# Reports from blocks of 14 scatter steps instead of 28, and a layer's bias added to the residual in an earlier group

## The chip, the core and the metric

The kernel runs on one core of a Trainium2 chip. A core has five engines with queues of their own: TensorE (PE in the profile, with PEld for its weight loads), VectorE (DVE), ScalarE (ACT), GpSimd (POOL) and SyncE (SP, which here only issues DMAs). They meet through semaphores: an instruction can wait until a semaphore has a value, and DMAs raise one when they land. The metric is the device time of one execution in microseconds (us).

## The reference

Four graph layers over 3125 nodes with 256 features and 50,000 edges sorted by destination, each added to its input and normalised:

```python
edge_index = jnp.stack([src, dst])
x = _layernorm(x + _L0_gnn_ref(x, edge_index, edge_weight, L0_gnn_weight, L0_gnn_bias), axis=-1)
x = _layernorm(x + _L1_gnn_ref(x, src, dst, edge_weight, L1_gnn_W, L1_gnn_b), axis=-1)
x = _layernorm(x + _L2_gnn_ref(x, src, dst, edge_weight, ...), axis=-1)
x = _layernorm(x + _L3_gnn_ref(x, src, dst, ...), axis=-1)
```

The first layer (L0) is the one that the change touches. It multiplies by a weight matrix, sums over the edges and adds a bias:

```python
support = x @ weight
messages = edge_weight[:, None] * support[col]
output = jax.ops.segment_sum(messages, row, num_segments=N)
return output + bias          # and then x + output, normalised
```

There `row` is `src` and `col` is `dst`. The second and third layers sum over the same edges, the fourth takes maxima over neighbours.

## The kernel before

The nodes are padded to 25 tiles of 128. The edges become a dense matrix A of 3200 x 3200 numbers in HBM (`adjacency`), whose rows are destinations, and the sums of the first three layers are matrix products with it.

**The scatter.** The edges go in 392 steps of 128. PE and DVE find for each edge its place in A and the sum of the weights that fall on it; GpSimd then writes one step with one indirect DMA (`scatter`, L599). Since the edges are sorted by destination, later steps write later rows of A. The steps stand in `BLOCKS` = 14 blocks of `CB` = 28. Ahead of a block GpSimd loads a number that says which tiles of A must have been zeroed (`zeroed`, L744) and waits for them. Five steps into the next block it waits until all DMAs of the block before have landed, on a semaphore of that block, and raises `blocks_done` (`block_done`, L749). Behind the scatter stand the 392 indirect DMAs of `leave_edges` (L653 to L658), which prepare the list for the fourth layer.

**The first layer's groups.** The 25 row tiles of A are taken in six groups (`GROUPS0`): tiles 0 to 4, 5 to 9, 10 to 14, 15 to 19, 20 to 22 and 23 to 24. For a group SP first waits until `blocks_done` has the number of blocks that reach into it, counted on the chip from the smallest destination of each block (`need`, L472 and L473), and then loads the tiles chunk by chunk, five column chunks of 640 each (L478), into a ring of five. ACT makes the high part of each tile (L1461) and of the features (L1462), DVE the low part (`split0`, L983), and PE multiplies the parts (L1749 to L1753). When a chunk's products are complete, DVE adds them to what the earlier groups gave (`add_group`, L975). In a group's loop over chunks DVE splits two tiles, adds the chunk before, and splits the rest.

**The end of the layer.** In the last group each chunk is finished as well: PE multiplies by the weights (`dense0`, L1762), DVE adds the residual `XA` to the product (`take`, L1049), then the bias over five tiles at once (`sum_layer`, L1073), then come statistics (L1024, L1030), a square root on ACT, and the scaling into `XB` (L1042). Three of the five chunks are finished inside the last group's loop, two at the start of the second layer, between its splits (L1004).

Of the kernel before, what the change touches and what calls it, by code (L numbers as in the profile page):

```python
# [28 lines left out]
VIEW = WIDE + 2  # L29
BLOCKS, RUN = 14, 14  # L30
BATCHES = BLOCKS * RUN
# [43 lines left out]
def build(nc, src_steps, dst_steps, w_steps, src_flat, dst_flat, w_flat, x, W0, b0, W1L, b1L, eps, W1, b1, g1, be1,  # L75
# [11 lines left out]
    with ExitStack() as ctx:  # L87
# [212 lines left out]
        slow_read, slow_max, slow_set = sem("slow_read"), sem("slow_max"), sem("slow_set")  # L300
        scattered = [sem(f"scattered{b}") for b in range(BLOCKS)]
        slow_in, slow = sem("slow_in"), sem("slow")
        small_ready, key_ready = sem("small_ready"), sem("key_ready")
        hi_ready, split_ready, lo_ready = sem("hi_ready"), sem("split_ready"), sem("lo_ready")
        blocks_done, need_ready, y0_out = sem("blocks_done"), sem("need_ready"), sem("y0_out")
        reach_ready, flag_ready = sem("reach_ready"), sem("flag_ready")
        a_in = [sem(f"a_in{j}") for j in range(GT)]
# [250 lines left out]
        def _(pool):  # L558
# [36 lines left out]
            def scatter(t):  # L595

                if t % GROUP == 0:
                    pool.wait_ge(placed, t // GROUP + 1)
                pool.indirect_dma_start(out=A, out_offset=bass.IndirectOffsetOnAxis(ap=place_i[:, t:t + 1], axis=0),  # L599
                                        in_=total[:, t:t + 1], in_offset=None).then_inc(scattered[t // CB], 16)  # L600

            def scatter_serially():
# [5 lines left out]
                def step(t, b, i):  # L608
# [23 lines left out]
                    while n:  # L632
# [12 lines left out]
                    pool.indirect_dma_start(out=A, out_offset=bass.IndirectOffsetOnAxis(ap=one_i[:, 0:1], axis=0),  # L645
                                            in_=one[:, 1:2], in_offset=None, compute_op=ALU.add).then_inc(scattered[b], 16)
                    hold(pool, "pool", scattered[b], 16 * i + 16)

# [100 lines left out]
            def block_done(b):  # L749
                pool.wait_ge(scattered[b], 16 * CB)  # L750
                pool.sem_inc(blocks_done, 1)
# [23 lines left out]
        def _(v):  # L775
# [287 lines left out]
            def take_layer(c, layer, y=tmp):  # L1063
                dst = lambda j: y[:, j, :]
                if layer == 0:
                    take(c, "L0", tile(XA, c), dst)
                else:
                    take(c, "L1", lambda j: rows["b1L"][0][:, :], dst)

            def sum_layer(ch, c, layer, y=tmp):  # L1070
                flat_y = y[:, :, :].rearrange("p t d -> p (t d)")
                if layer == 0:
                    ch.link(v.tensor_tensor(y[:, :, :], y[:, :, :], row_group("b0"), ALU.add))  # L1073
                else:
                    ch.link(v.scalar_tensor_tensor(out=flat_y, in0=flat_y, scalar=0.0, in1=tiles(XB, c).rearrange("p t d -> p (t d)"),
                                                   op0=ALU.max, op1=ALU.add))
                statistics(ch, lambda j: y[:, j, :])
# [15 lines left out]
            for g in range(len(GROUPS0)):  # L1093
                for c in range(NG):

                    ahead = 2 if c else 0
                    split0(g, c, GROUPS0[g][:ahead])
                    if before_this is not None:
                        add_group(*before_this)
                    split0(g, c, GROUPS0[g][ahead:])  # L1100
                    before_this = (g, c)
                    if g == len(GROUPS0) - 1 and c >= 2:
                        take_layer(c - 2, 0)
                        sum_layer(straight(), c - 2, 0)
                        reciprocals(straight(), ln("L0", c - 2))
                        norm_layer(c - 2, 0)
# [900 lines left out]
```

## Time and profile before

| What | us |
|---|---|
| three timed runs, median (lowest to highest) | 2505.34 (2504.49 to 2506.42) |
| the profiled execution | 2512.55 |
| its span, from the first to the last instruction | 2511.0 |
| PE busy | 2043.8 (81%) |
| DVE busy | 1641.4 (65%) |
| POOL busy | 1468.3 (58%) |
| ACT busy | 687.8 (27%) |

The profile is of one execution; times in it count from the span's start. It shows which engine was busy when, what each instruction waited for, and how long DMAs took to land. The shares are means over all layers, so a change in one stage has to be read from that stage's rows.

### The profile page before, as it was taken

What the parts mean: (1) busy time and instruction counts of PE and PEld (TensorE: products, weight loads), DVE (VectorE), ACT (ScalarE), POOL (GpSimd) and SP (SyncE); (2) the same over time, 40 slices, a digit from 0 to 9 for tenths busy, and PEclk for the clock granted to TensorE, in tenths of its full rate; (3) what the DMA queues carried; (4) which work ended last, traced back from release to release, by engine and by line L of the source; (5) the groups of instructions that cost most, each with busy time, mean ns of one, the idle gap of its engine ahead of it and who ended that gap; (6) DMA issues with size and microseconds to landing.
All of it is one profiled execution on the core that took longest, in us unless ns stands there. A gap on an engine that the chain in (4) does not pass through costs nothing. (4 is left out here: it accounts for less than half of the span.)

```text
span 2511.0 us, 35717 instructions
## 1 busy us (share of the span) xinstructions
PE 2043.8 (81%) x12221; PEld 1542.7 (61%) x12221; DVE 1641.4 (65%) x3099; ACT 687.8 (27%) x1395; POOL 1468.3 (58%) x1439
## 2 busy tenths in 40 slices
PE   2979799174689999799987798778998888999994
PEld 1867699174588998788875554336654464544353
DVE  8999855143674445633345369995489974589776
ACT  0000055043145453445544332221210012010015
POOL 2777777777777777773037745774567323467111
PEclk9595599587899999899988899999999998999997
DMA  8770066043245554455540346985567533467302
GB/s 330 279 225 2 15 175 168 11 132 105 53 122 142 138 151 114 124 136 154 144 126 22 111 172 227 328 313 184 189 235 268 182 104 125 165 229 253 126 26 68
DMA packets 168079, 387.58 MB, mean 154 GB/s; under 512 B 50269, under 2 KB 74951, under 8 KB 164716
## 3 DMA queue, kind: packets, MB, share of 16 engines
q1 hardware_dynamic: 114764, 320.30, 39.1%
q0 software_dynamic: 53152, 65.14, 9.5%
q8 instruction: 97, 1.59, 0.3%
q14 instruction: 66, 0.54, 0.1%
HBM read 256.02 MB, written 129.29 MB: 153 GB/s over the span
## 5 line engine op out<-in xcount | busy, mean ns | idle before, releaser
L1876 PE MATMUL bank<-o_ring,h_parts 128*128 128x392 bf16 x3600 | 668.8, 333 | 75.2 <-DVE XA L1221 44.1
L1876 PEld LDWEIGHTS bank<-o_ring,h_parts 128*128 128x128 bf16 x3600 | 330.8, 99 | 389.1 <-issue 99.7
L683 POOL DMA_INDIRECT rings<-pool_in,list_src x408 | 402.9, 987 | 284.5 <-DVE rings L1233 166.4
L1221 DVE TENSOR_TENSOR XA<-bank,XA 128x784 f32<-128x784 f32 x480 | 461.3, 968 | 119.3 <-PE bank L1876 118.7
L658 POOL DMA_INDIRECT places_and_list<-il_val,il_idx x392 | 438.3, 1118 | 135.3 <-issue 130.0
L599 POOL DMA_INDIRECT adjacency<-total,place_i x392 | 400.6, 1022 | 146.5 <-issue 118.2
L1004 DVE TENSOR_TENSOR lo_ring<-a_ring,hi_ring 128x640 fp32r<-128x640 f32 x250 | 204.2, 826 | 261.8 <-ACT x_hi_ring L1435 256.7
L1724 PE MATMUL bank<-hi_ring,x_hi_ring 128*128 128x320 f32 x1000 | 235.3, 317 | 27.8 <-DVE lo_ring L1004 23.4
L1429 ACT ACTIVATE hi_ring<-a_ring 128x640 fp32r<-128x640 f32 x250 | 184.3, 737 | 219.8 <-DMA a_ring<-adjacency 199.7
L1726 PE MATMUL bank<-lo_ring,x_hi_ring 128*128 128x320 f32 x1000 | 232.2, 314 | 0.0
L1728 PE MATMUL bank<-hi_ring,x_lo 128*128 128x320 f32 x1000 | 231.7, 314 | 0.0
L1461 ACT ACTIVATE hi_ring<-a_ring 128x640 fp32r<-128x640 f32 x125 | 92.0, 736 | 505.3 <-DMA a_ring<-adjacency 505.2
L877 DVE TENSOR_SCALAR same_key<-bank,keyE 128x384 bf16<-128x384 f32 x392 | 215.6, 609 | 8.4 <-PE bank L1659 7.9
L1749 PE MATMUL bank<-hi_ring,x_hi_ring 128*128 128x320 f32 x500 | 119.5, 321 | 123.6 <-DVE lo_ring L983 121.8
L1233 DVE SCALAR_TENSOR_TENSOR rings<-rings,seg 128x256 f32<-128x256 f32 x408 | 194.6, 477 | 27.2 <-DMA rings<-pool_in,list_src 8.8
L983 DVE TENSOR_TENSOR lo_ring<-a_ring,hi_ring 128x640 fp32r<-128x640 f32 x125 | 101.3, 824 | 165.9 <-ACT x_hi_ring L1462 164.1
L1659 PE MATMUL bank<-ident,keyE 128*128 128x128 f32 x784 | 188.4, 386 | 11.2 <-DVE w_before L868 6.4
L1724 PEld LDWEIGHTS bank<-hi_ring,x_hi_ring 128*128 128x128 f32 x1000 | 170.7, 193 | 33.0 <-DVE x_lo L1015 18.6
L1556 ACT ACTIVATE h_parts<-h_rest 128x256 bf16<-128x256 f32 x75 | 30.8, 416 | 536.9 <-DVE h_rest L1253 536.9
L704 POOL DMA_INDIRECT a_ring<-running_max,end_row x75 | 71.7, 955 | 173.8 <-PE bank L1944 159.3
L1726 PEld LDWEIGHTS bank<-lo_ring,x_hi_ring 128*128 128x128 f32 x1000 | 171.4, 192 | 0.0
L1728 PEld LDWEIGHTS bank<-hi_ring,x_lo 128*128 128x128 f32 x1000 | 171.2, 192 | 0.0
(281 smaller groups left out, 2974.7 us busy)
## 6 DMA issues: line engine op xcount, KB each, us to landing
a_ring<-adjacency SPq DMA_DIRECT2D x375, 320.0 KB
running_max<-rings SPq DMA_DIRECT2D x102, 512.0 KB, 3.4
adjacency<-AT SPq DMA_DIRECT2D x25, 1600.0 KB, 6.4
o_ring<-picks SPq DMA_DIRECT2D x50, 784.0 KB, 5.7
o_ring<-places SPq DMA_DIRECT2D x25, 784.0 KB, 5.9
picks<-o_ring SPq DMA_DIRECT2D x25, 784.0 KB, 5.1
rings<-pool_in,list_src POOLq DMA_INDIRECT x408, 4.2
pool_in<-AT SPq DMA_DIRECT2D x10, 640.0 KB, 3.3
```

The source lines that it names most:

```text
L599: pool.indirect_dma_start(out=A, out_offset=bass.IndirectOffsetOnAxis(ap=place_i[:, t:t + 1], axis=0), in_=total[:, t:t + 1], in_offset=No ...
L658: pool.indirect_dma_start(out=IL, out_offset=bass.IndirectOffsetOnAxis(ap=il_idx[:, t:t + 1], axis=0), in_=il_val[:, t:t + 1], in_offset=N ...
L683: pool.indirect_dma_start(out=g_ring[:, u, :], out_offset=None, in_=H[l], in_offset=bass.IndirectOffsetOnAxis(ap=list_src[:, t:t + 1], axis=0)
L877: v.tensor_scalar(same_key[:, t % EQS, :], key_rows[i % 2][:, u * P:(u + 3) * P], key[:, t:t + 1], None, ALU.is_equal).then_inc(eq_ready, 1)
L1004: v.tensor_tensor(lo_ring[:, j, :], a_ring[:, j, :], hi_ring[:, j, :].bitcast(F32), ALU.subtract).then_inc(split_ready, 1)
L1221: v.tensor_tensor(run, got, run, ALU.max).then_inc(chunk_free, 1)
L1233: v.scalar_tensor_tensor(out=s_ring[:, u, :], in0=s_ring[:, (u - 1) % RING, :], scalar=seg[:, r:r + 1], in1=g_ring[:, u, :], op0=ALU.min, ...
L1659: last = pe.transpose(key_rows[i % 2][:, u * P:(u + 1) * P], keyE[:, c].to_broadcast([P, P]), ident[:, :])
L1724: pe.matmul(bank[2 * f + o][:, 0:PIECE], x_hi, a_hi[o], start=first, stop=False)
L1726: pe.matmul(bank[2 * f + o][:, 0:PIECE], x_hi, a_lo[o], start=False, stop=False)
L1728: last = pe.matmul(bank[2 * f + o][:, 0:PIECE], x_lo, a_hi[o], start=False, stop=final)
L1876: last = pe.matmul(out[o], h_parts[:, m % H_SLOTS, part, f * P:(f + 1) * P], o_ring[:, m % O_SLOTS, cols[o]], start=l < 2 and part == 0 an ...
```

## The change

The scatter's 392 steps stand in 28 blocks of 14 instead of 14 blocks of 28. The 28 blocks share four semaphores in turn: a block's report waits until the semaphore counts its own steps and those of all blocks that used it before. A new semaphore `x_bias` and five new adds on DVE write the residual plus the first layer's bias into `XB`, one chunk at a time, in the loop of the third group (`g == 2`). The take at the layer's end adds `XB` instead of `XA`, and the add of the bias behind it is gone.

```diff
-BLOCKS, RUN = 14, 14
+BLOCKS, RUN = 28, 7
+S_TURNS = 4
...
-        scattered = [sem(f"scattered{b}") for b in range(BLOCKS)]
+        scattered = [sem(f"scattered{b}") for b in range(S_TURNS)]
...
+        x_bias = sem("x_bias")
...
                 pool.indirect_dma_start(out=A, out_offset=bass.IndirectOffsetOnAxis(ap=place_i[:, t:t + 1], axis=0),
-                                        in_=total[:, t:t + 1], in_offset=None).then_inc(scattered[t // CB], 16)
+                                        in_=total[:, t:t + 1], in_offset=None).then_inc(scattered[t // CB % S_TURNS], 16)
...
             def block_done(b):
-                pool.wait_ge(scattered[b], 16 * CB)
+                pool.wait_ge(scattered[b % S_TURNS], 16 * CB * (b // S_TURNS + 1))
                 pool.sem_inc(blocks_done, 1)
...
                 if layer == 0:
-                    take(c, "L0", tile(XA, c), dst)
+                    v.wait_ge(x_bias, c + 1)
+                    take(c, "L0", tile(XB, c), dst)
...
-                if layer == 0:
-                    ch.link(v.tensor_tensor(y[:, :, :], y[:, :, :], row_group("b0"), ALU.add))
-                else:
+                if layer:
                     ch.link(v.scalar_tensor_tensor(out=flat_y, in0=flat_y, scalar=0.0, in1=tiles(XB, c).rearrange("p t d -> p (t d)"),
                                                    op0=ALU.max, op1=ALU.add))
...
                     before_this = (g, c)
+                    if g == 2:
+
+                        v.tensor_tensor(tiles(XB, c), tiles(XA, c), row_group("b0"), ALU.add).then_inc(x_bias, 1)
                     if g == len(GROUPS0) - 1 and c >= 2:
                         take_layer(c - 2, 0)
```

On GpSimd's queue, the end of the scatter before: the last block and the first DMAs of `leave_edges`. A wait for `scattered` is a report; it holds what stands behind it.

```order
L746 TENSOR_LOAD reach_i
L746 ISA x2
L599 DMA adjacency<-total,place_i 10291200x1 [waits tiles_zero]
L599 DMA adjacency<-total,place_i 10291200x1 x3
L599 DMA adjacency<-total,place_i 10291200x1 [waits placed]
L599 DMA adjacency<-total,place_i 10291200x1 [waits scattered12]
L599 DMA adjacency<-total,place_i 10291200x1 x6
L599 DMA adjacency<-total,place_i 10291200x1 [waits placed]
L599 DMA adjacency<-total,place_i 10291200x1 x7
L599 DMA adjacency<-total,place_i 10291200x1 [waits placed]
L599 DMA adjacency<-total,place_i 10291200x1 x7
L658 DMA places_and_list<-il_val,il_idx 84610x1 [waits scattered13,left_ready,il_zeroed]
```

The same place of the change, from the report of the 26th block on; its lines are three further down in the file.

```order
L602 DMA adjacency<-total,place_i 10291200x1 [waits scattered1]
L602 DMA adjacency<-total,place_i 10291200x1 x6
L602 DMA adjacency<-total,place_i 10291200x1 [waits placed]
L602 DMA adjacency<-total,place_i 10291200x1
L749 TENSOR_LOAD reach_i
L749 ISA x2
L602 DMA adjacency<-total,place_i 10291200x1 [waits tiles_zero]
L602 DMA adjacency<-total,place_i 10291200x1 x4
L602 DMA adjacency<-total,place_i 10291200x1 [waits scattered2]
L602 DMA adjacency<-total,place_i 10291200x1 [waits placed]
L602 DMA adjacency<-total,place_i 10291200x1 x7
L661 DMA places_and_list<-il_val,il_idx 84610x1 [waits scattered3,left_ready,il_zeroed]
```

Behind the last load of `reach_i` there are now 14 steps instead of 28, and the last report ahead of the end (`scattered2`, of the 27th block) covers 378 steps instead of 364.

On DVE in the first layer's last group before, the end of one chunk and the start of the next chunk's splits:

```order
L1049 TENSOR_TENSOR tmp<-bank,XA 128x256 [waits z_ready] x5
L1073 TENSOR_TENSOR tmp<-tmp,row_b_105 128x1280 [waits z_free]
L1024 BN_STATS stats<-tmp 128x6 [waits dve]
L1024 BN_STATS stats<-tmp 128x6 x4
L1030 BN_AGGR mv<-stats 128x2 [waits dve]
```

The same place of the change:

```order
L1052 TENSOR_TENSOR tmp<-bank,XB 128x256 [waits x_bias,z_ready]
L1052 TENSOR_TENSOR tmp<-bank,XB 128x256 [waits z_ready] x4
L1027 BN_STATS stats<-tmp 128x6 [waits z_free]
L1027 BN_STATS stats<-tmp 128x6 x4
L1033 BN_AGGR mv<-stats 128x2 [waits dve]
```

And on DVE in the change's third group, first and second chunk, where L978 and L986 are L975 and L983 of before:

```order
L986 TENSOR_TENSOR lo_ring<-a_ring,hi_ring 128x640 [waits hi_ready] x5
L1106 TENSOR_TENSOR XB<-XA,row_b_105 128x1280
L986 TENSOR_TENSOR lo_ring<-a_ring,hi_ring 128x640 [waits hi_ready] x2
L978 TENSOR_TENSOR AT<-bank,AT 128x320 [waits y0_out,a_used]
L978 TENSOR_TENSOR AT<-bank,AT 128x320 [waits y0_out] x3
L986 TENSOR_TENSOR lo_ring<-a_ring,hi_ring 128x640 [waits hi_ready] x3
L1106 TENSOR_TENSOR XB<-XA,row_b_105 128x1280
```

The add over 1280 columns has moved from behind the takes to between a chunk's last split and the next chunk's first.

## Rows read from the trace of the kernel before

**Rows 1.** The page's busy tenths in 40 slices of 62.8 us, PE.

```profile
PE   2979799174689999799987798778998888999994
```

**Rows 2.** PE's timeline: start us, us, engine, line, [idle before <-releaser]; two groups' first matmuls.

```profile
513.47 0.87 PE L1749 MATMUL bank<-hi_ring,x_hi_ring 128*128 128x320 f32 x2 [64.33 <-DVE lo_ring L983]
...
594.22 0.87 PE L1749 MATMUL bank<-hi_ring,x_hi_ring 128*128 128x320 f32 x2 [34.90 <-DVE lo_ring L983]
```

**Rows 3.** SP's timeline, the loads of the fourth and fifth groups.

```profile
508.32 8.80 SPq L478 DMA_DIRECT2D a_ring<-adjacency  x6
...
587.93 28.06 SPq L478 DMA_DIRECT2D a_ring<-adjacency  x16
```

**Rows 4.** The scatter's line, L599: durations in ns, idle time before it, landing.

```profile
L599 POOL DMA_INDIRECT adjacency<-total,place_i x392: 954/959/1960, 59.9 to 582.4; - x196
...
  DMA adjacency<-total,place_i: 4.2, 2
...
DMA to landing us min/median/max: 2.1/2.1/5.4
```

**Rows 5.** GpSimd's timeline: steps 321, 335, 377 and 391.

```profile
488.38 0.96 POOL L599 DMA_INDIRECT adjacency<-total,place_i  x1 [0.30 <-issue]
...
506.07 0.96 POOL L599 DMA_INDIRECT adjacency<-total,place_i  x1 [0.30 <-issue]
...
564.69 0.96 POOL L599 DMA_INDIRECT adjacency<-total,place_i  x1 [0.30 <-issue]
...
582.37 0.96 POOL L599 DMA_INDIRECT adjacency<-total,place_i  x1 [0.30 <-issue]
```

**Rows 6.** DVE's timeline: one add of the bias, and what follows it.

```profile
658.23 1.49 DVE L1073 TENSOR_TENSOR tmp<-tmp,row_b 128x1280 f32<-128x1280 f32 x1
659.76 0.43 DVE L1024 BATCH_NORM_STATS2 stats<-tmp 128x6 f32<-128x256 f32 x1
```

**Rows 7.** GpSimd's timeline beside the five adds of the bias.

```profile
642.98 1.19 POOL L658 DMA_INDIRECT places_and_list<-il_val,il_idx  x1 [0.30 <-issue]
...
658.59 1.97 POOL L658 DMA_INDIRECT places_and_list<-il_val,il_idx  x1 [0.30 <-issue]
...
674.97 1.67 POOL L658 DMA_INDIRECT places_and_list<-il_val,il_idx  x1 [0.30 <-issue]
...
712.27 1.42 POOL L658 DMA_INDIRECT places_and_list<-il_val,il_idx  x1 [0.30 <-issue]
...
725.65 1.82 POOL L658 DMA_INDIRECT places_and_list<-il_val,il_idx  x1 [0.30 <-issue]
```

**Rows 8.** GpSimd's timeline, the scatter's pause in the early stretch.

```profile
176.28 0.96 POOL L599 DMA_INDIRECT adjacency<-total,place_i  x1 [3.94 <-DMA adjacency<-total,place_i]
```

**Rows 9.** Timelines of GpSimd and DVE: the reduction over partitions and its first reader.

```profile
35.51 0.68 POOL L590 PARTITION_ALL_REDUCE reach_all<-reach  x1 [16.42 <-DVE reach L829]
...
36.77 0.16 DVE L842 TENSOR_SCALAR reach<-reach_all 1x14 f32<-1x14 f32 x1
```

**Rows 10.** PE's timeline in the first layer's last group.

```profile
653.10 4.41 PE L1762 MATMUL bank<-W0s,AT 128*128 128x256 f32 x12 [6.73 <-DVE tmp L1049]
...
668.22 5.37 PE L1762 MATMUL bank<-W0s,AT 128*128 128x256 f32 x12 [5.46 <-DVE tmp L1049]
...
684.35 5.49 PE L1762 MATMUL bank<-W0s,AT 128*128 128x256 f32 x12 [5.52 <-DVE tmp L1049]
```

**Rows 11.** PE's timeline at the start of the second layer.

```profile
698.35 0.53 PE L1724 MATMUL bank<-hi_ring,x_hi_ring 128*128 128x320 f32 x2 [0.95 <-issue]
...
722.46 0.87 PE L1724 MATMUL bank<-hi_ring,x_hi_ring 128*128 128x320 f32 x2 [6.28 <-DVE lo_ring L1004]
...
734.85 0.53 PE L1724 MATMUL bank<-hi_ring,x_hi_ring 128*128 128x320 f32 x2 [0.87 <-DVE lo_ring L1004]
```

**Rows 12.** GpSimd's timeline, the end of the list's preparation.

```profile
1160.54 0.56 POOL L667 DMA_DIRECT2D idx_f<-places_and_list  x1
1287.92 0.55 POOL L669 DMA_DIRECT2D places<-idx_b  x1 [126.81 <-DVE idx_b L930]
```

More of the change, by code:

```diff
@@ L645, in step @@
                     pool.indirect_dma_start(out=A, out_offset=bass.IndirectOffsetOnAxis(ap=one_i[:, 0:1], axis=0),
-                                            in_=one[:, 1:2], in_offset=None, compute_op=ALU.add).then_inc(scattered[b], 16)
-                    hold(pool, "pool", scattered[b], 16 * i + 16)
+                                            in_=one[:, 1:2], in_offset=None, compute_op=ALU.add).then_inc(scattered[b % S_TURNS], 16)
+                    hold(pool, "pool", scattered[b % S_TURNS], 16 * i + 16 + 16 * CB * (b // S_TURNS))
                 for b in range(BLOCKS):
```

## The prediction

> **What bounds the kernel now.** I read the views in this order: the page's busy slices, PE's timeline, the queue of SP, the scatter's own line, and then DVE against PE at the end of the first layer. In the page's slices PE has two troughs before the middle of the program, at about 440 to 500 us and 560 to 600 us [rows 1]. PE's timeline gives their sizes: the first matmul of the fourth group of the first layer stood idle for 64.33 us and the first of the fifth group for 34.90 us [rows 2]. Both are put down to DVE, but DVE had nothing to split: the loads themselves came late. On SP's queue the fourth group's first load goes out at 508.32 and the fifth's at 587.93, each some 5 to 6 us ahead of its matmul [rows 3]. What SP waited for is the scatter on GpSimd, which runs from 59.9 to 582.4 us without a pause [rows 4]: step 335, the last that the fourth group asks for, was issued at 506.07, 2.25 us before the load, and the very last step, 391, at 582.37, 5.56 us before it [rows 3, 5]. So from 449 us to about 600 us the first layer runs at the scatter's pace, and what counts is how many steps a group must wait for.
>
> How many that is I count from the destination numbers that the reference draws. The six groups reach 79, 160, 240, 319, 368 and 392 steps far. In blocks of 28 they wait for 84, 168, 252, 336, 392 and 392 steps; in blocks of 14 for 84, 168, 252, 322, 378 and 392. The first three and the last don't change, the fourth and the fifth wait for 14 steps less.
>
> **The change part by part.** *The fourth group.* It can start at the landing of step 321 (issued at 488.38) in place of step 335: 506.07 - 488.38 = 17.7 us earlier [rows 5]. By itself this gives nothing, because the group then ends earlier and PE waits longer for the fifth.
>
> *The fifth group.* This one is on the path. It waited for the very last step; now it waits for step 377, the 14th before the last, issued at 564.69, 17.68 us before step 391 [rows 5]. The last step's landing took 5.56 us up to the load, the median step 2.1 [rows 3, 4], so with 2.25 us the load leaves at 566.9 in place of 587.9: **21.0 us earlier**. Bounds: 17.7 (if step 377 also lands late) and 21.0. What is late next? The sixth group still needs step 391. Its first load is the 16th from 587.93 and leaves at 587.93 + 28.06 - 0.33 = 615.7 [rows 3], so 594.7 in the new order before anything else shifts; step 391 lands at 587.9. While the fifth group runs beside the last 14 steps these go slower: a step takes 1.26 us alone, but the 70 steps from 488.38 to 582.37, of which about half lay beside the fourth group, took 1.34 [rows 5]. With 0.17 us more on each of 14 steps that is 2.4 us, so 590.3. The sixth group's cover is 4.4 us, and I cost its wait at nothing.
>
> *The scatter itself gets later*, and every microsecond of it comes off the 21.0. Three things delay it. First, the five adds of the bias now stand in the third group (about 400 to 449 us), beside steps 253 to 290. Before, the same instruction, 1.49 us long, ran beside the list's indirect DMAs, of the same kind as the scatter's with its median of 0.96 us; beside the five adds they took 1.19, 1.97, 1.67, 1.42 and 1.82 us [rows 4, 6, 7]. The mean excess is 0.65 us, five of them **3.3 us**; bounds 5 x 0.23 = 1.2 and 5 x 1.01 = 5.1. The Trainium skill (SBUF — State Buffer, section "SBUF: two separate sides") says that a DVE operation with two SBUF inputs and a GpSimd operation that reads SBUF exclude each other for the whole instruction. The rows agree in kind: every one of the five steps is longer. Were a step held up for an add's full length, as that page has it, the five would cost up to 5 x 1.49 = 7.5 us (an estimate from the page's rule), and the gain would be 4.2 us smaller than the sum below.
>
> Second, GpSimd waits for each block's landing five steps into the next, so there are 14 waits more. If the landing takes longer than the steps already queued, the engine runs dry. That happened once, for 3.94 us at 176.28 [rows 8]; all the scatter's idle time for its own landings is 4.2 us in 2 places [rows 4], so twelve of the thirteen waits inside the scatter cost nothing, since a landing of 2.1 us hides behind five steps of 1.26. The one that cost stood where weights and fills are loaded. Of the added waits three (steps 13, 41, 69) fall in that early stretch. Bounds 0 and 3 x 3.64 = 10.9 us (3.94 less the usual 0.30); I take **1.5**, near nothing, because two of the three old ones there cost nothing either. Third, the reduction over partitions that precedes the first step handles 57 columns instead of 29. It took 0.68 us and ended 0.58 us before its reader began [rows 9]. Twice as long would show by 0.1; with small DVE operations of double width I take **0.2**, bounds 0 and 0.7. In sum the scatter is 5.0 us later, bounds 1.2 and 16.7.
>
> *The bias leaves the end of the layer.* There stood five adds of 1.49 us, with the hand-over 1.52 us from one start to the next (658.23 to 659.76) [rows 6]. Three are inside the last group, where DVE adds, takes the products, normalises and only then splits for the next: PE stands idle there for 6.73, 5.46 and 5.52 us, waiting for DVE each time [rows 10], so all three come off: 4.6 us. The wait for the bias that is added in front of each take is long met. The fourth and fifth stand at the start of the second layer, ahead of splits for which PE waits 6.28 and 0.87 us [rows 11]: they give 1.5 and at most 0.9. **7.0 us** in all; bounds 0 (another wait takes the add's place each time) and 7.6. The add's own 1.49 us in the third group costs DVE nothing: it lies ahead of the trough of 64.33 us.
>
> *Behind it.* The second and third layers are a sequence of PE, DVE and ACT that can move forward as a whole. GpSimd's list comes 392 DMAs after the scatter; it ends at 1160.54 + 0.56 and then waits 126.81 us for DVE [rows 12]. It ends some 7 us later and is asked for some 23 us earlier: the cover falls to about 97 us and holds.
>
> The sum: 21.0 - 5.0 + 7.0 = **23.0 us**. The profiled execution took 2512.55 us (span 2511.0, and 1.55 outside), so 2489.5 for a profiled execution. The timed runs have a median of 2505.34, 7.2 below the profiled one; the stretches are the same, so 2505.34 - 23.0 = **2482.3 us**.
>
> **The rivals.** *The scatter's delays eat more* (gain 6 to 16, time 2489 to 2499). The same mechanism as above at its upper bounds: adds at 5.1 and early waits at 8 or more make the scatter 14 us later, gain 21.0 - 14 + 7.0 = 14, 2491. For it speaks the stall of 3.94 in the early stretch, against it that it was alone.
>
> *The landing of the last step decides* (gain about 17 to 20). If the tail of 14 steps loses more than 6.8 us beside the fifth group (2.4 expected and the cover of 4.4), the sixth group waits. For that a step would have to take 1.26 + 6.8/14 = 1.75 us on average, and the 70 steps took 1.34 [rows 5]; where it happens, it takes 3 to 6 us from the gain, 2485 to 2488.
>
> *The saved time is given back* (within 5 us of before). The list on GpSimd would have to be what the third layer's end waits for. Its cover of 126.81 us speaks against it; I see no other place that does not move along.
>
> *Slower.* Each report makes GpSimd's queue stand until the block has landed. If every one of the 14 added waits cost what the one at 176.28 cost, the scatter would end 14 x 3.64 = 51 us later: 2505.3 + 51 + 3.5 - 28 = 2532. It turns slower from a mean of (28.0 - 3.5)/14 = 1.75 us on each added wait. Against it: twelve of thirteen cost nothing.
>
> *The change does not report earlier.* If the counts of steps above were wrong and the fifth group still waited for all 392, only the bias would be left: 7.0 - 3.5 = 3.5 us gain, 2502.
>
> **How the numbers follow.** Forecast (gain 17 to 28, the sixth group's wait included): 0.72. Larger delays of the scatter: 0.14. Given back: 0.05. Slower: 0.05. No earlier report: 0.04. What a measurement can tell is about 0.2%, 5 us, so faster holds the first two and a little: 0.87; same 0.08; slower 0.05. The range from 2476 (the favourable bounds, 21.0 - 1.2 + 7.6 = 27.4, and 2 us for the timed runs' own spread of 2504.49 to 2506.42) to 2494 (gain 11: most of the larger delays) leaves out about 2 in 10.
>
> **What would show it.** In the changed profile the first loads of the fourth and fifth groups on SP's queue at about 495.5 and 572, PE's first matmul of the fifth group at about 578 in place of 594.22, and the sixth group's loads following without a pause. GpSimd's scatter should end at about 590 with its steps beside the bias adds at 1.2 to 2.0 us; a second or third pause like the one at 176.28 would mean the larger delays. DVE's statistics should stand right behind the fifth take, and PE's idle time there should be near 5.2, 3.9 and 4.0 us. It would be wrong if the first load of the fifth group came later than 580, or if the second layer's first matmul, now at 698.35 [rows 11] and by the sum at about 678, were earlier by less than 15 us.

## The result, and the profile after

| | before | changed |
|---|---|---|
| timed beside each other, median | 2505.88 (4 runs, 2504.49 to 2512.66) | 2482.43 (4 runs, 2474.63 to 2486.83) |
| once more, in a later set | 2505.50 (9 runs) | 2482.28 (5 runs) |
| profiled execution | 2512.55 | 2486.83 |
| its span | 2511.0 | 2485.3 |

The change makes the kernel faster, by 23.4 us between the medians: the ratio is 0.990 with a 95% interval of 0.988 to 0.992, and 0.9904 (0.9888 to 0.992) in the second measurement. The forecast was 2482.3.

PE's timeline of the changed kernel, first matmuls of the fourth and fifth groups, beside [rows 2]:

```profile
499.37 0.87 PE L1754 MATMUL bank<-hi_ring,x_hi_ring 128*128 128x320 f32 x2 [48.69 <-DVE lo_ring L986]
...
575.57 0.87 PE L1754 MATMUL bank<-hi_ring,x_hi_ring 128*128 128x320 f32 x2 [29.36 <-DVE lo_ring L986]
```

The fourth begins 14.1 us earlier and the fifth 18.65. SP's queue shows the loads that they waited for (the fourth's first, the fifth's first, and the sixth's first, which in the kernel before left at 615.67):

```profile
493.77 2.23 SPq L481 DMA_DIRECT2D a_ring<-adjacency  x5
...
570.23 57.57 SPq L481 DMA_DIRECT2D a_ring<-adjacency  x25
...
600.49 0.33 SPq L481 DMA_DIRECT2D a_ring<-adjacency  x1
```

Against [rows 3] the fourth's comes 14.55 us earlier, the fifth's 17.7 and the sixth's 15.2. The scatter on GpSimd, as [rows 4, 5] had it: steps 321, 377 and 391, the first DMA of the list behind them, and then the line's own view:

```profile
491.52 0.96 POOL L602 DMA_INDIRECT adjacency<-total,place_i  x1 [0.30 <-issue]
...
567.98 0.96 POOL L602 DMA_INDIRECT adjacency<-total,place_i  x1 [0.30 <-issue]
...
587.13 0.96 POOL L602 DMA_INDIRECT adjacency<-total,place_i  x1 [0.30 <-issue]
594.09 0.96 POOL L661 DMA_INDIRECT places_and_list<-il_val,il_idx  x1 [6.00 <-DMA adjacency<-total,place_i]
```

```profile
L602 POOL DMA_INDIRECT adjacency<-total,place_i x392: 954/958/2238, 60.1 to 587.1; - x196
...
  DMA adjacency<-total,place_i: 4.9, 5
```

The fifth group's load leaves 570.23 - 567.98 = 2.25 us behind step 377: it waits for that step and no longer for the last one, which is issued 19 us later. The scatter is 3.3 us late at step 377 and 4.8 at the last. Its waits for its own landings are 4.9 us in all, hardly more than the 4.2 of before, with one pause at the same place as [rows 8]:

```profile
176.24 0.96 POOL L602 DMA_INDIRECT adjacency<-total,place_i  x1 [3.73 <-DMA adjacency<-total,place_i]
```

On DVE the statistics now stand right behind the fifth take, where [rows 6] had the add between them, and PE waits less at the layer's end and in the second layer than in [rows 10, 11]:

```profile
625.85 0.42 DVE L1052 TENSOR_TENSOR tmp<-bank,XB 128x256 f32<-128x256 f32 x1 [0.48 <-PE bank L1767]
626.42 0.43 DVE L1027 BATCH_NORM_STATS2 stats<-tmp 128x6 f32<-128x256 f32 x1
```

```profile
636.19 4.92 PE L1767 MATMUL bank<-W0s,AT 128*128 128x256 f32 x12 [5.26 <-DVE tmp L1052]
...
650.41 4.54 PE L1767 MATMUL bank<-W0s,AT 128*128 128x256 f32 x12 [4.06 <-DVE tmp L1052]
...
664.18 4.54 PE L1767 MATMUL bank<-W0s,AT 128*128 128x256 f32 x12 [3.98 <-DVE tmp L1052]
...
677.23 0.53 PE L1729 MATMUL bank<-hi_ring,x_hi_ring 128*128 128x320 f32 x2 [0.95 <-issue]
...
701.86 0.87 PE L1729 MATMUL bank<-hi_ring,x_hi_ring 128*128 128x320 f32 x2 [5.26 <-DVE lo_ring L1007]
```

The second layer begins at 677.23 in place of 698.35, 21.1 us earlier. GpSimd's list still has cover; its view beside [rows 12]:

```profile
1164.58 0.56 POOL L670 DMA_DIRECT2D idx_f<-places_and_list  x1
1266.50 0.54 POOL L672 DMA_DIRECT2D places<-idx_b  x1 [101.36 <-DVE idx_b L933]
```

Between the fifth group and the second layer something came and went that the forecast did not have. These are the sums over two stretches in which PE has the same work, first from the fifth group's first matmul to the sixth group's second chunk, then from there to the second layer. A line has the stretch, its length, the busy time and the instructions of PE, PEld, DVE, ACT and POOL, PE's granted clock (its mean over the stretch, as a share of full speed), the DMA share and GB/s. The kernel before:

```profile
594.22:625.27 31.05, 28.45 (x180) 28.22 (x181) 20.16 (x36) 17.18 (x34) 24.34 (x23) 0.94 0.62 163
...
625.27:698.35 73.08, 50.90 (x230) 42.94 (x231) 45.33 (x109) 12.17 (x27) 56.31 (x56) 0.84 0.18 46
```

and the changed one:

```profile
575.57:611.37 35.80, 30.35 (x180) 29.32 (x181) 20.21 (x36) 16.99 (x34) 23.40 (x23) 0.91 0.62 145
...
611.37:677.23 65.86, 48.10 (x231) 40.69 (x231) 41.07 (x106) 12.04 (x27) 50.62 (x51) 0.90 0.21 51
```

The first stretch is 4.75 us longer: PE is idle for 5.45 us instead of 2.60, and busy 1.90 longer at a lower granted clock. The second is 7.22 shorter: 4.4 us less idle time, which is the bias (moved alone it gives 4.62, below), and 2.8 us less busy time for the same matmuls, at a granted clock of 0.90 instead of 0.84. So 18.65 - 4.75 + 7.22 = 21.1.

PE's waits in the first stretch, the kernel before and then the changed one:

```profile
625.27 0.62 PE L1749 MATMUL bank<-hi_ring,x_hi_ring 128*128 128x320 f32 x2 [2.60 <-DVE lo_ring L983]
```

```profile
593.99 0.54 PE L1754 MATMUL bank<-hi_ring,x_hi_ring 128*128 128x320 f32 x2 [0.82 <-DVE lo_ring L986]
...
598.02 0.56 PE L1754 MATMUL bank<-hi_ring,x_hi_ring 128*128 128x320 f32 x2 [2.04 <-DVE lo_ring L986]
...
611.37 0.53 PE L1754 MATMUL bank<-hi_ring,x_hi_ring 128*128 128x320 f32 x2 [2.60 <-DVE lo_ring L986]
```

The wait of 2.60 is in both; the two inside the fifth group are new. DVE had nothing to split there, because ACT, the first reader of a loaded tile, waited for loads. The fifth group's tiles that were loaded around the scatter's end came late:

```profile
591.94 0.74 ACT L1466 ACTIVATE hi_ring<-a_ring 128x640 fp32r<-128x640 f32 x1 [2.99 <-DMA a_ring<-adjacency]
...
596.07 0.74 ACT L1466 ACTIVATE hi_ring<-a_ring 128x640 fp32r<-128x640 f32 x1 [3.09 <-DMA a_ring<-adjacency]
```

The second of these loads left at 587.92, 0.8 us behind the scatter's last step, and ACT had it 8.15 us later. The experiments below show that this goes with the scatter's end and not with the time or the tile. In seven of the kernels (the change in both its profiles, the blocks alone, the twenty adds, the bias in the fifth group, the leads of one and of ten steps) the fifth group's loads run beside the last step, which is issued anywhere from 581.9 to 616.9. In each of them a load that left within 3 us of that step took 7.1 to 8.6 us until ACT, waiting for it, read it, and PE waited 1.6 to 3.5 us inside the fifth group. In six others (the kernel before, the bias alone, and four with blocks of 8) no load is in flight then; there none that ACT waited for took more than 5.5 us, and PE has no such wait. (The kernel with seven groups has the sixth group's loads in that place, and one of them took 6.9 us.)

### The profile page after: what moved, and what is told of

Its sections match the earlier page's. It is cut to its first block and busy times, and to the rows that moved or that the text cites. A ratio compares the mean times of both kernels' runs of the same rounds, so it can differ in the third digit from the quotient of the medians.

```text
span 2485.3 us, 35787 instructions
## 1 busy us (share of the span) xinstructions
PE 2047.0 (82%) x12221; PEld 1546.2 (62%) x12221; DVE 1641.6 (66%) x3099; ACT 686.9 (28%) x1395; POOL 1470.5 (59%) x1439
## 5 line engine op out<-in xcount | busy, mean ns | idle before, releaser
L1664 PE MATMUL bank<-ident,keyE 128*128 128x128 f32 x784 | 193.8, 396 | 11.4 <-DVE w_before L871 6.6
L986 DVE TENSOR_TENSOR lo_ring<-a_ring,hi_ring 128x640 fp32r<-128x640 f32 x125 | 101.4, 824 | 142.4 <-ACT x_hi_ring L1467 140.0
```

The source lines that it names most:

```text
L1664: last = pe.transpose(key_rows[i % 2][:, u * P:(u + 1) * P], keyE[:, c].to_broadcast([P, P]), ident[:, :])
```

## The experiments

Each time stands beside a median of the kernel before on the same chip; the ratio is the comparison. The sets ran on different chips, so two kernels of different sets are best compared by their gains.

**The two halves.** Only the blocks (`BLOCKS, RUN = 28, 7` and the four semaphores; bias as before):

> Only the 28 blocks on four semaphores; the bias stays at the layer's end on DVE, as before. Theory (the sum's first term, less the part of the scatter's delay that is not the adds): the fifth group's first load leaves 18 to 20 us earlier than 587.9, at 568 to 570, and nothing at the layer's end changes, so the whole gains 18 to 20 us over before, 2486 to 2488. PE's idle times at the layer's end stay near 6.7, 5.5 and 5.5 us. Rival 1 (the early waits for landings cost): two or more pauses of some 4 us ahead of step 84, the gain at most 15 us. Rival 2 (most of the gain is the bias): at most 10 us. Rival 3 (given back): less than 5 us. The scatter's step 291, at 450.51 before and 453.65 in the change, tells the adds' own price: 451.5 to 452 if the five adds cost about 1.9 us, 450.5 if they make the whole 3.1 us.

Only the bias (the new add under `if g == 2`, takes from `XB`; 14 blocks of 28 as before):

> Only the bias is moved to the third group; the scatter reports by 14 blocks of 28 as before, so the fifth group waits for the last step. Theory: the adds make the scatter 1.9 to 3.3 us later, all of which shows in the fifth group's first load (590 to 591 in place of 587.9), and the layer's end gives 7.0 us: 4 to 5 us faster than before, 2501 to 2502. Rival 1 (another wait takes the add's place at the layer's end): 2 to 3 us slower than before, 2508. Rival 2 (an add beside a scatter step costs nothing): 7 us faster, 2499. If the two halves of the change add up, this gain and that of the blocks alone sum to the whole change's 23.4 us.

The blocks alone took 2488.92 us beside 2506.72 (ratio 0.992, 0.9907 to 0.9934), 17.8 less; the bias alone 2500.64 (0.9964, 0.995 to 0.9979), 6.1 less. The sum, 23.9, is the whole change's 23.4 within the error (each interval reaches some 3.5 us to either side). PE's timelines, first of the blocks, then of the bias: the fifth group's start, one wait at the layer's end, the second layer's start.

```profile
574.22 0.87 PE L1752 MATMUL bank<-hi_ring,x_hi_ring 128*128 128x320 f32 x2 [30.98 <-DVE lo_ring L986]
...
637.33 4.39 PE L1765 MATMUL bank<-W0s,AT 128*128 128x256 f32 x12 [6.74 <-DVE tmp L1052]
...
682.56 0.53 PE L1727 MATMUL bank<-hi_ring,x_hi_ring 128*128 128x320 f32 x2 [0.95 <-issue]
```

```profile
594.21 0.88 PE L1752 MATMUL bank<-hi_ring,x_hi_ring 128*128 128x320 f32 x2 [34.11 <-DVE lo_ring L984]
...
653.76 4.64 PE L1765 MATMUL bank<-W0s,AT 128*128 128x256 f32 x12 [5.22 <-DVE tmp L1050]
...
694.32 0.53 PE L1727 MATMUL bank<-hi_ring,x_hi_ring 128*128 128x320 f32 x2 [0.96 <-issue]
```

With the blocks alone the fifth group starts 20.0 us earlier, but the second layer only 15.8: the 4.2 us are lost behind the scatter's end, as in the whole change (2.1 of them are idle time of PE, in one wait at 594.57). With the bias alone the fifth group starts when it did (594.21 against 594.22), so the adds did not make it 1.9 to 3.3 us late as expected, which is what rival 2 had, and the layer's end gives its share. Its sums over the stretch from the sixth group's second chunk to the second layer:

```profile
625.91:694.32 68.41, 50.85 (x230) 43.59 (x231) 40.83 (x106) 12.02 (x26) 52.57 (x53) 0.85 0.19 49
```

PE's busy time is that of before (50.90), and its idle time 17.56 instead of 22.18: 4.62 us for three adds.

**What an add costs the scatter.** `for _ in range(3)` ahead of the add in the third group, and each waits for the one before:

> As the change, but each of the five adds in the third group is done four times, one behind the other (15 adds of 1.49 us more, with the same result), to measure what an add costs the scatter beside it. DVE itself has the time: the trough behind the third group is 48.7 us long. Theory (an add holds up the step beside it by a part of its length, 0.38 us as the change's own steps say: 3.1 less 1.3 us by five adds): the scatter 5.7 us later, the fifth group's first load at 576 in place of 570.2, 2488. Rival 1 (the prediction's 0.65 us): 9.8 us later, 2492. Rival 2 (the step waits for the add's full 1.49 us): 22 us later, 2505. Rival 3 (no contact; the scatter's delay in the change is something else): no change, 2482.

2487.52 beside 2506.72 (0.9922, 0.9909 to 0.9935): a gain of 19.2 us, 4 less than the change's. Steps 252 and 291 on GpSimd bound the stretch of the adds; with none of them there (the blocks alone) and with twenty:

```profile
398.31 0.96 POOL L602 DMA_INDIRECT adjacency<-total,place_i  x1 [0.30 <-issue]
...
452.12 0.96 POOL L602 DMA_INDIRECT adjacency<-total,place_i  x1 [0.30 <-issue]
```

```profile
398.14 1.32 POOL L602 DMA_INDIRECT adjacency<-total,place_i  x1 [0.31 <-issue]
...
459.87 1.22 POOL L602 DMA_INDIRECT adjacency<-total,place_i  x1 [0.30 <-issue]
```

53.81 against 61.73 us: 7.9 us for twenty adds, 0.40 each. It is one profile against one, in a stretch that varies by up to 3.4 us between profiles with five adds (next experiment), so the price may lie anywhere from 0.2 to 0.6. The theory's 0.38 fits; 0.65 and the full 1.49 would have been 13 and 30 us. The twenty adds stand in chains of four, one directly behind the other. Inside a chain steps went on, most of them at 1.22 us in place of 0.96, and no add was longer than 1.49 us.

**The bias elsewhere.** `if g == 4` in place of `if g == 2`, so in the fifth group:

> As the change, but the five adds of the bias stand in the fifth group instead of the third, where only one or two of them still run beside the scatter. Theory (the adds cost the scatter 0.35 us each and DVE nothing): the fifth group's first load leaves 1.5 to 2 us earlier, at 568.4, and DVE, which idles 2 us and more in each chunk there, hides them: 2480 to 2481. Rival 1 (in the fifth group DVE is on the path, since PE waits for its splits there twice, 0.82 and 2.04 us): 3 to 5 us slower than the change, 2485 to 2487. Rival 2 (no contact between adds and scatter): 2482.

2485.25 beside 2509.41 (0.9906, 0.9891 to 0.9921): the change's ratio. The theory fell: the scatter was not earlier (step 377 at 568.43; 567.98 in the change). Without any add steps 252 to 291 still took 54.8 us, and the early pause was 0.95 longer. The eight profiles with five adds in that stretch (the lead of one step, which has pauses of its own there, left out) took 53.4 to 56.8 us for it (mean 55.0), the four without 53.4 to 54.8 (53.9): the adds' 1.1 us are not larger than what it varies by.

**Finer blocks.** `BLOCKS, RUN = 49, 4`:

> As the change, but 49 blocks of 8 steps: the fifth group waits for step 367 in place of 377, the fourth for step 319 in place of 321, and there are 21 reports more. Theory (the last landing decides from here on): the fifth group's first load leaves 10 steps of 1.26 us earlier, at about 557.6 in place of 570.2, but the sixth group's loads, which followed without a wait at 596.9, now wait for the last step's landing at about 593 to 594, so only 3 us come through: 2479 to 2480. Rival 1 (the last landing does not decide): 10 to 12 us faster than the change, 2470 to 2472. Rival 2 (each added report holds GpSimd's queue, by even 0.3 us): the scatter ends 6 us or more later, 2486 or more.

2470.79 beside 2506.72 (0.985, 0.9836 to 0.9864): a gain of 35.9 us, 12.5 more than the change's. PE's timeline of it, the fifth and sixth groups and the second layer:

```profile
557.29 0.87 PE L1754 MATMUL bank<-hi_ring,x_hi_ring 128*128 128x320 f32 x2 [17.57 <-DVE lo_ring L986]
...
594.51 0.87 PE L1754 MATMUL bank<-hi_ring,x_hi_ring 128*128 128x320 f32 x2 [7.65 <-DVE lo_ring L986]
...
664.79 0.39 PE L1729 MATMUL bank<-hi_ring,x_hi_ring 128*128 128x320 f32 x1 [0.95 <-issue]
```

The mechanism was the theory's: the sixth group now waits for the last landing, with PE idle for 7.65 us. Its size wasn't; the time is the one that rival 1 had. I had set the sixth group's first load at 596.9 in the change, where SP's wait is over; the load itself leaves at 600.49, when the ring is free. In blocks of 8 it leaves at 587.98, 12.5 us earlier, and the second layer starts 12.4 earlier. That is 4.4 us because the last step is issued at 582.71 instead of 587.13, mainly since the pause at step 89 isn't there (3.4 us; the rest varies), and 8.1 us because the load follows that step by 5.3 us instead of 13.4: the fifth group began 18.3 us earlier, all its loads left before the scatter's end and none was slow behind it, so the ring was free when the last landing came. Twenty-one more reports cost nothing that shows.

**The lead.** The wait for a block's landing one step into the next block (`t == b * CB`), and ten (`t == b * CB + 9`), instead of five:

> As the change, but GpSimd waits for a block's landing one step into the next block instead of five. Theory (the five steps are what makes a report free): a landing takes 2.1 us from its issue and one step of 1.26 us covers part of it, so each of the 27 waits inside the scatter shows with 0.8 us or more, 22 us in sum, and the ones in the early stretch with some 4 us more each, 10 to 20 us; the scatter ends 25 to 45 us later and the whole is 2507 to 2527, slower than before the change. This is the rival that the prediction called slower, made to happen. Rival (GpSimd's queue never runs dry, whatever the place of the wait): 2482, no change.

> As the change, but GpSimd waits for a block's landing ten steps into the next block instead of five. With blocks of 8 the pause of 3.73 us at step 89 was gone; there the waits stand at other steps. Theory (a landing that takes 9 us, as that of step 83 does, outlasts five steps and not ten, and the queue reaches a wait far ahead of the step behind it, so that the report is not later): the pause goes, the scatter and the fifth group's first load are 3.4 us earlier, 566.8, and the whole is 2479. Rival 1 (the report is later by the five steps): the fifth group's first load at 572 to 573, 2484 to 2485. Rival 2 (the pause has to do with the number of blocks, not with the lead): it stays, 2482.

With one step 2516.45 beside 2509.41 (1.0031, 1.0017 to 1.0045), slower than before the change; with ten 2478.47 (0.9887, 0.9872 to 0.9901). The scatter's line in each:

```profile
L602 POOL DMA_INDIRECT adjacency<-total,place_i x392: 952/958/2069, 60.1 to 616.9; - x196
...
  DMA adjacency<-total,place_i: 26.9, 11
```

```profile
L602 POOL DMA_INDIRECT adjacency<-total,place_i x392: 954/958/2205, 60.1 to 581.9; - x196
...
  DMA adjacency<-total,place_i: 0.9, 3
```

Without the lead the last step is 29.8 us later than in the change. Thirteen of the 27 waits inside the scatter show, as pauses of 1 to 4.8 us, 39 us in sum (the view puts only 26.9 of its idle time down to landings); the others cost nothing, where the theory had 0.8 us or more at each. With ten steps the last step is 5.2 us earlier, and the fifth group's first matmul stands at 570.60 instead of 575.57, so the report itself isn't late (its load leaves at 564.93, 2.25 us behind step 377 again). So the lead is what makes a report free, as the first theory had it, though its sum is right with another split; the second theory holds. The semaphores of the changed profile show why five steps nearly suffice. From the issue of a block's last step to its report they have 2.15 us where no loads run, 3.3 to 4.3 beside a group's loads, 5.2 to 6.1 beside the early loads of weights and fills, and 10.2 for step 83; five steps of 1.26 us cover all but that one, whose wait is the pause at step 89.

**Combinations.** Blocks of 8 with the bias in the fifth group, with tile 23 and tile 24 as groups of their own (`range(20, 23), range(23, 24), range(24, NT)`), and with a lead of ten (`if b > 1 and t == b * CB + 1: block_done(b - 2)`):

> Blocks of 8 steps, and the bias added in the fifth group. With blocks of 8 the second layer's first matmul came 12.4 us earlier than in the change (664.79 against 677.23) and PE stands idle for 7.65 us ahead of the sixth group, which waits for the last landing. Theory (from there on every microsecond of the scatter counts, and DVE has time beside PE's wait): the scatter ends 1.5 to 2 us earlier than with blocks of 8 alone, and so does the whole: 2468.5 to 2469.5, and the idle time ahead of the sixth group is shorter by as much. Rival (the adds delay the fifth group's end past the last landing): 2471 or more.

> Blocks of 8 steps, and the last group split in two: tile 23 alone, then tile 24 alone. With blocks of 8 PE waits 7.65 us ahead of the sixth group for the last landing. Tile 23 needs 384 of the steps, which have landed by 576, ahead of the fifth group's end at about 587. Theory (only the last tile has to wait): tile 23 fills the idle time, and behind the last landing stands half the split and product work: 4 to 7 us faster than blocks of 8 alone, 2464 to 2467. Rival (a group of one tile per chunk is DVE's: four adds of 0.4 us and a split of 0.8 for each 1.6 us of PE, and the chunks of the last group are paced by the normalisation, not by the products): no gain or a loss of 1 to 3 us, 2470 to 2474.

> Blocks of 8 steps, and each block's landing is waited for ten steps behind it, two blocks on, instead of five. With blocks of 8 there was no pause in one profile and one of 1.95 us at step 93 in another. Theory (with the lead the pause can't come, and the rest is the same): the scatter ends at 582 to 583 at the latest step, the sixth group's first load at 588, the whole 2470 to 2471, as blocks of 8 with five steps or up to 2 us better. Rival (reports are now late, since a wait stands further back): the fifth group's first load 3 to 6 us later than 551.9; as the last landing decides there, the whole still 2470 to 2472.

The first took 2478.94 beside 2509.41 (0.9886, 0.9871 to 0.9901). With blocks of 8 the fifth group runs beside the last steps, and so did all five adds: four steps there took 2.11 to 2.24 us each, and the last came at 585.30, after 582.71 without. The theory fell. The rival's time came, but not its mechanism: PE waited 13.04 us ahead of the sixth group, so the fifth group did not end past the last landing. The profile shows no loss (second layer at 664.22); why the timed runs gain 5 us less than blocks of 8 alone (30.5 against 35.9) stays open. The second took 2475.81 beside 2505.50 (0.9875, 0.9857 to 0.9894). By the medians that is 4.8 us slower than the third on the same chip; the intervals overlap. So there was no gain and perhaps a loss, as its rival had it. The last of PE's three waits at its layer's end:

```profile
656.94 4.73 PE L1767 MATMUL bank<-W0s,AT 128*128 128x256 f32 x12 [5.76 <-DVE tmp L1052]
```

With the two before it (6.23 and 5.05 us) these are 1 to 1.8 us more than in the change (5.26, 4.06, 3.98); that the smaller last group is the reason fits, but was not tested by itself. The third took 2470.97 beside 2505.50 (0.9852, 0.9828 to 0.9875), the same as blocks of 8 with five steps. On its chip it beats the change, run there once more, by 11 us, and either beats the kernel before by about 35.

**The last landing.** On top of the third, ten DMAs of the list ahead of the last report (`if t == lead - 1: block_done(BLOCKS - 1)` in `leave_edges`):

> Blocks of 8 with a lead of ten steps, and GpSimd issues the first ten DMAs of the list (which write another buffer) ahead of its wait for the last scatter step, so that its DMA queue doesn't stand still at the scatter's end. In every profile so far the last step's landing took 5 to 6 us against a median of 2.1, and loads that were in flight in the 2 to 8 us behind that step were slow. Theory (the landing is late because nothing follows it on the queue): the last landing comes at about 2.5 us, the sixth group's first load leaves 3 to 4 us earlier than in the kernel without this (where PE's first matmul of the sixth group stood at 592.79), and the whole is 2467 to 2468. Rival 1 (the landing takes 5 to 6 us whatever follows it): no change, 2470 to 2472. Rival 2 (the list's DMAs run into the wait and delay the report): the sixth group's first load later by up to 5 us, 2474 to 2476.

2471.07 beside 2505.12 (0.9855, 0.9832 to 0.9879): no change. GpSimd's and SP's timelines, the last step, the first DMA of the list behind it, and the sixth group's first loads:

```profile
581.83 0.95 POOL L602 DMA_INDIRECT adjacency<-total,place_i  x1 [0.30 <-issue]
583.09 1.08 POOL L661 DMA_INDIRECT places_and_list<-il_val,il_idx  x1 [0.30 <-issue]
```

```profile
587.28 2.23 SPq L481 DMA_DIRECT2D a_ring<-adjacency  x5
```

The queue went on without a pause, and the load still left 5.45 us behind the last step. Here the landing took much the same whatever followed it: 5.35 us up to the report, and 6.10 in the third kernel, where nothing did.

The last kernel was the changed one once more:

> The changed kernel once more, unaltered, beside the two others on the same chip: 23 to 24 us faster than before, and 8 to 12 us slower than blocks of 8. In its profile the pause at step 89 is there again, at 3.5 to 4.7 us, and the fifth group's first load leaves at 570 to 571.

2482.28 beside 2505.50, as expected. Its pause at step 89 was 4.48 us, as expected too, but its fifth group's first load left at 567.43 and not at 570 to 571. The first matmul came at 572.75, 2.8 us ahead of the first profile, and yet the second layer at 677.19, the same: what was gained ahead of the scatter's end went behind it, with a wait of ACT for one load of 4.33 us.

## Why the prediction was right, and where it wasn't

The sum (23.0 us) and what bounds the kernel were right. The steps one by one:

- *The counts of steps, and the fifth group's wait for step 377*: right to 0.01 us in the 2.25 from step to load.
- *The scatter 5.0 us later*: 3.3 at step 377. The early waits, priced at 1.5, cost nothing in the change (step 98 at 187.60 against 187.65), and 0.7 with the blocks alone (a pause of 4.66). Between steps 98 and 252, where no add and no pause stands, the scatter lost 1.3 us more than before; no term of the sum had that, and its cause stays open. The stretch of the adds, steps 252 to 291, lost 1.9. The reduction's 0.2 is what step 0 shows. The adds' 3.3 was right as what the steps beside them lose: eight steps lost 3.56 us in the changed profile, most of it in two of them, as [rows 7] had it beside the list:

```profile
408.89 2.03 POOL L602 DMA_INDIRECT adjacency<-total,place_i  x1 [0.30 <-issue]
...
429.49 2.24 POOL L602 DMA_INDIRECT adjacency<-total,place_i  x1 [0.30 <-issue]
```

  As a cost of the scatter it was too much: the other steps of that stretch lost 1.7 us less than before (2.80 against 4.50). An add also moves the splits that would have met a step, which would explain it; no run tests that. By the blocks alone against twenty adds it is 0.40 each, 2.0 for five; with five adds the profiles show 1.1 in the mean and 0.1 with the bias alone. So the load came at 570.23, not 571.9. By the rule of the Trainium skill (SBUF — State Buffer, section "SBUF: two separate sides") a DVE operation with two SBUF inputs and a GpSimd operation that reads SBUF exclude each other for the whole instruction; if a step is such an operation, twenty adds could have cost up to 20 x 1.49 = 30 us (an estimate from that rule). They cost 7.9, so here the trace differs in size.
- *The sixth group's wait costs nothing*: true of SP's wait (the last report came at 593.3, SP asked at 596.4), though with 3.1 us of cover and not 4.4. But the step behind it, that from there on everything follows as before, failed. I counted what the steps lose beside the fifth group's loads, and not what the loads lose beside the scatter's end. The first stretch grew by 4.75 us in the changed kernel. Of these 2.85 are idle time, which every kernel with this overlap has (1.6 to 3.5); the other 1.90 are busy time at a lower granted clock and differ from profile to profile (0.4 with the lead of ten, 2.7 in the change's second profile). Blocks of 8, which put all of the fifth group's loads ahead of that place, show it from the other side. The landing, too, was late there: 5.56 us were taken for it, and it took 6.1, in the second profile 9.2.
- *The bias at the layer's end*: 4.6 predicted, 4.62 with the bias alone and 4.4 in the change. At the second layer's start 2.4 predicted, 1.5 measured (6.28 to 5.26, and the wait behind it from 0.87 to 0.41).
- *The list's cover*: about 97 predicted, 101.4 measured.

The second layer's start came out at 677.23 for a predicted 678 because the errors cancel, which is luck: the scatter's delay was too large by 1.7 us, the load was 0.95 faster to its matmul, the loss of 4.75 was missing, and 2.8 us of busy time came back at a higher granted clock. No term had the last; it was 1.5 in the change's second profile and 0.2 with the twenty adds. That the forecast met the median to 0.1 us is luck as well, since the four runs spread over 12. The changed profile gained 25.7 us where the medians gained 23.4. Some 3.4 us of that arise in the last layer, far behind the change (matmuls 22.9 us earlier at 2020, 26.4 at 2140), and 2.1 to 5.0 in each of the other twelve profiles. It is the profiled execution of before that lost time in this place. The sums in both over nearly the same matmuls:

```profile
2060.00:2100.00 40.00, 32.57 (x143) 23.56 (x142) 26.51 (x86) 11.78 (x40) 5.94 (x7) 0.84 0.22 73
```

```profile
2036.60:2074.60 38.00, 30.57 (x144) 22.15 (x143) 26.39 (x86) 11.77 (x40) 6.39 (x7) 0.91 0.24 77
```

PE is idle for 7.43 us in both. Its granted clock was 0.84 there in the kernel before and 0.91 in the changed one, and its busy time 2.0 us longer before.

Of the rivals, the larger delays, the gain given back and the missing report did not come. The slower one was right in its mechanism: taken to a lead of one step, the waits cost 29.8 us of scatter. What kept it away are the five steps of lead. The last landing did not decide in the change; it does as soon as the blocks are of 8.

## What to carry to other kernels

Where a consumer waits for a producer's report, count the report's granularity in the producer's steps; finer reports were free here as long as the wait stood some steps behind the work it waits for. When a group is moved forward, ask not only what it does to the work that it now runs beside, but what that work does to its loads. A cost read off the steps beside an instruction is gross: price it by repeating the instruction and measuring the whole stretch.

## What the runs showed of the hardware

The scatter's last step landed late in every profile. From its issue to its report it took 5.2 to 6.1 us in the six kernels in which no load was in flight then, and 5.9 to 9.4 us in the seven in which the fifth group's loads were; the median step of the kernel before landed after 2.1. (The expectation of the experiment on the last landing, 5 to 6 us in every profile so far, had missed the longer ones.) In the same microseconds the loads moved slowly. The DMA view of the changed kernel, for 589 to 595 and 595 to 600 us:

```profile
DMA packets 191, 0.39 MB, mean 66 GB/s; under 512 B 37, under 2 KB 37, under 8 KB 191
```

```profile
DMA packets 684, 1.26 MB, mean 251 GB/s; under 512 B 194, under 2 KB 194, under 8 KB 684
```

In the first window the loads' 172 packets took 84.5% of the time of the 16 DMA engines, in the second their 556 packets 68.3%: some 0.47 us a packet against 0.10, by these numbers.

That the queue runs dry is not the cause. What is stays open. One difference of that step is in the code: 50,000 edges fill 390.6 steps of 128, so step 390 holds 48 padded edges and step 391 nothing else, and by the code two of three padded edges go to spare cells that lie close together. The profiles of the kernel before and of the bias alone have the landings one by one there: steps 378 to 389 landed after 2.1 us, step 390 after 3.4 and 3.2, step 391 after 5.4 and 5.2. The excess grows about as the number of padded edges, 48 to 128. That fits, but it is not shown to be the cause: a kernel that doesn't write the padding, or doesn't wait for it, was not tried.
